# Expert weights loaded and split, and the first batch's norm and gate made, inside the last two attention passes

### Which function is being tuned?

```python
x = x + xattn(layernorm(x), ctx)       # 16 heads, 240 keys and 16 "dca" keys with a softmax of their own
x = x + ffn(layernorm(x))              # below

def ffn(x, gate_W, W1, b1, W2, b2):    # 6 experts, the best 2 of each batch
    gate_logits = einsum('bd,ed->be', x.mean(axis=1), gate_W)
    topk_vals, topk_idx = top_k(softmax(gate_logits), 2)
    topk_vals = topk_vals / topk_vals.sum(axis=-1, keepdims=True)
    h  = gelu(einsum('bsd,bkdf->bksf', x, W1[topk_idx]) + b1[topk_idx][:, :, None, :])   # W1: 6 x 512 x 352
    eo = einsum('bksf,bkfd->bksd', h, W2[topk_idx]) + b2[topk_idx][:, :, None, :]        # W2: 6 x 352 x 512
    return einsum('bk,bksd->bsd', topk_vals, eo)
```

### Which lines change?

A new class holds the constants that both blocks use, the buffers of the experts are allocated over those attention buffers that are free by then (W1's high and low parts over the projections' buffers, W2's low part over the even batches' stacked keys and queries, W2's high part over the odd batches'), and the step "pro" of the expert block is gone. W1 is loaded at the end of "later" and split, both parts, by GpSimd in "last". W2's high parts are made by ScalarE after the probabilities of "last"; its low parts by VectorE, three experts in "tail" and three in the experts' "first". The norm, the transposes and the gate of batch 0 are made in "last". The wait for the last store of the attention block moves to the front of the experts' SyncE program. The core of the diff:

```diff
         with ExitStack() as stack:
-            attention_phase(nc, stack, early, moe, x, ctx, Wq, bq, Wk, bk, Wv, bv, Wdca, bdca, qn_w,
-                            qn_b, kn_w, kn_b, kd_w, kd_b, Wo, bo, x2_dram, vd_dram)
+            even = stacked_buffers(nc, stack, x, ctx, 0)
+        moe.add_second_low(nc, outer)
         with ExitStack() as stack:
-            ffn_phase(nc, stack, moe, x2_dram, gate_W, W1, b1, W2, b2, out)
+            odd = stacked_buffers(nc, stack, x, ctx, 1)
+        moe.add_second_high(nc, outer)
+        with ExitStack() as stack:
+            attention_phase(nc, stack, shared, early, even, odd, moe, x, ctx, Wq, bq, Wk, bk, Wv, bv, Wdca,
+                            bdca, qn_w, qn_b, kn_w, kn_b, kd_w, kd_b, Wo, bo, x2_dram, vd_dram)
+        with ExitStack() as stack:
+            ffn_phase(nc, stack, shared, moe, x2_dram, b2, out)
...
+def stacked_buffers(nc, stack, x, ctx, par):
...
+    if par == 1:
+        with ExitStack() as short:
+            buffers["wkv_raw"] = short.enter_context(nc.sbuf_tensor("wkv_raw", [P, CC, 2 * D], F32))
+    for name, shape, dt in (
+        ("QS", [3 * HD + 4, HP, G, S], F32R), ("KS", [3 * HD + 4, HP, G, TOK], F32R),
+        ("v", [P, NC, D], F32),
+    ):
+        buffers[name] = stack.enter_context(nc.sbuf_tensor(f"{name}{par}", shape, dt))
     return buffers
...
+        self.w1_lo = sb("w1_lo", [P, NE, KC, self.FF], F32R)
...
+        self.w1_hi = sb("w1_hi", [P, NE, KC, self.FF], F32R)
...
+    def add_second_low(self, nc, stack):
+        self.w2_lo = stack.enter_context(nc.sbuf_tensor("w2_lo", [P, self.NE, self.FC, self.D], F32R))
+    def add_second_high(self, nc, stack):
+        self.w2_hi = stack.enter_context(nc.sbuf_tensor("w2_hi", [P, self.NE, self.FC, self.D], F32R))
...
+    def load_first(self, eng, e):
+        eng.dma_start(self.w1_lo[:, e, :, :].bitcast(F32),
+                      self.W1[e].rearrange("(c p) f -> p c f", p=P)).then_inc(self.loaded[e], 16)
+    def load_second(self, eng, e):
+        FC, FR, done = self.FC, self.FR, self.loaded[self.NE + e]
+        eng.dma_start(self.w2_lo[:, e, 0:FC - 1, :].bitcast(F32),
+                      self.W2[e, 0:(FC - 1) * P].rearrange("(c p) n -> p c n", p=P)).then_inc(done, 16)
+        eng.dma_start(self.w2_lo[0:FR, e, FC - 1, :].bitcast(F32),
+                      self.W2[e, (FC - 1) * P:self.FF]).then_inc(done, 16)
...
                 sp.wait_ge(ctx_rdy, B - 1)
                 sp.wait_ge(q_in, STACKED * B)
                 sp.wait_ge(k_in, STACKED * B)
+                wait_evac(sp, "later", "V0", B - 2)
+                wait_evac(sp, "later", "V1", B - 2)
                 moe.load_small(sp)
-                for n in range(EARLY_LOADS):
-                    moe.load(sp, n)
+                for e in range(EARLY_LOADS):
+                    moe.load_second(sp, e)
...
-            if step in WOUT:
+            if step in WOUT and step in ATTN:
                 sp.wait_ge(x2_st, 16 * b)
             if step in ATTN:
                 sp.dma_start(xres[:, :, :], x_t[b]).then_inc(r_ld, 16)
+            if step == "later":
+                for e in range(moe.NE):
+                    moe.load_first(sp, e)
             if step == "last":
-                for n in range(EARLY_LOADS, 2 * moe.NE):
-                    moe.load(sp, n)
+                for e in range(EARLY_LOADS, moe.NE):
+                    moe.load_second(sp, e)
...
+        def moe_constants():
+            wait_evac(pool, "later", "V0", B - 2)
+            wait_evac(pool, "later", "V1", B - 2)
+            pool.wait_ge(q_in, STACKED * B)
+            pool.wait_ge(k_in, STACKED * B)
+            pool.memset(moe.ones[:, :], 1.0).then_inc(moe.const, 1)
+            pool.memset(moe.euler[:, :], EULER).then_inc(moe.const, 1)
+            pool.memset(moe.lg[:, :], LEAST).then_inc(moe.const, 1)
+        def split_first(e):
+            pool.wait_ge(moe.loaded[e], 16)
+            pool.tensor_copy(moe.w1_hi[:, e, :, :], moe.w1_lo[:, e, :, :].bitcast(F32)
+                             ).then_inc(moe.w1_hi_rdy, 1)
+            pool.wait_ge(moe.w1_hi_rdy, e + 1)
+            pool.tensor_tensor(moe.w1_lo[:, e, :, :], moe.w1_lo[:, e, :, :].bitcast(F32),
+                               moe.w1_hi[:, e, :, :].bitcast(F32), ALU.subtract).then_inc(moe.w1_lo_rdy, 1)
+        def moe_row_root():
+            pool.wait_ge(moe.ln_ag, T)
+            pool.tensor_tensor(moe.rs[:, :], moe.mv[:, :, 1], eps_ln[:, :], ALU.add).then_inc(moe.ln_rs, 1)
+            pool.wait_ge(moe.ln_rs, 1)
+            pool.tensor_tensor(moe.rs[:, :], moe.rs[:, :], neg_half[:, 0:T], ALU.pow).then_inc(moe.ln_rs, 1)
+        def moe_power():
+            pool.wait_ge(moe.const, 3)
+            pool.wait_ge(moe.g_pick, 3)
+            pool.tensor_tensor(moe.gd[:, 1:2], moe.euler[:, :], moe.gd[:, 0:1], ALU.pow).then_inc(moe.g_pow, 1)
...
+            if step == "later":
+                moe.load_gate(pool)
+            if step == "last":
+                moe_constants()
+                for e in range(moe.NE):
+                    split_first(e)
+                    if e == moe.NE - 3:
+                        moe_row_root()
...
+            if step == "last":
+                moe_power()
...
+        def moe_transposes(b):
+            pe.wait_ge(moe.xh_rdy, T)
+            for j in range(2):
+                bank = begin(pe, "last", f"FX{j}", b)
+                for k in range(2):
+                    for t in range(T):
+                        last = pe.transpose(bank[:, (k * T + t) * P:(k * T + t + 1) * P],
+                                            moe.xh[:, t, (2 * j + k) * P:(2 * j + k + 1) * P], ident[:, :])
+                last.then_inc(full[u.bank("last", f"FX{j}")], 1)
+        def moe_gate_logits(b):
+            bank = begin(pe, "last", "FG", b)
+            pe.wait_ge(moe.const, 3)
+            pe.wait_ge(moe.gs_rdy, 1)
+            pe.matmul(bank[:, 0:moe.NE], moe.ones[:, :], moe.gsum[:, :], start=True, stop=True
+                      ).then_inc(full[u.bank("last", "FG")], 1)
...
             if attn:
                 shift_transposes(step, b)
+            if step == "last":
+                moe_transposes(b)
...
                 scores_t(b, par, 0)
                 scores_t(b, par, 1)
+            if step == "last":
+                moe_gate_logits(b)
...
+            if step == "last":
+                for j in range(2):
+                    bank = wait_full(act, step, f"FX{j}", b)
+                    act.activation(moe.xT[0][:, 2 * j:2 * j + 2, :],
+                                   bank[:, :].rearrange("p (a n) -> p a n", a=2),
+                                   ACT.Copy).then_inc(moe.x_hi, 1)
...
+            if step == "last":
+                act.preload_act_table_set(GELU_TABLES)
+                for e in range(moe.NE):
+                    if e == moe.NE - 1:
+                        wait_full(act, step, "PV3", b)
+                    act.wait_ge(moe.loaded[moe.NE + e], 32)
+                    for whole, hi in moe.second_parts(e):
+                        act.activation(hi, whole.bitcast(F32), ACT.Copy).then_inc(moe.w2_hi_rdy, 1)
...
+        def moe_row_stats():
+            dve.wait_ge(moe.x_ld, 16)
+            for t in range(T):
+                dve.bn_stats(moe.st6[:, t, :], moe.x[:, t, :]).then_inc(moe.ln_st, 1)
+            dve.wait_ge(moe.ln_st, T)
+            carry_wait(dve, scratch)
+            for t in range(T):
+                dve.bn_aggr(moe.mv[:, t, :], moe.st6[:, t, :]).then_inc(moe.ln_ag, 1)
+        def moe_row_norm():
+            dve.wait_ge(moe.ln_rs, 2)
+            for t in range(T):
+                dve.tensor_scalar(moe.xh[:, t, :], moe.x[:, t, :], moe.mv[:, t, 0:1], moe.rs[:, t:t + 1],
+                                  ALU.subtract, ALU.mult).then_inc(moe.xh_rdy, 1)
+        def moe_gate_sums():
+            NE = moe.NE
+            for j in range(2):
+                dve.wait_ge(moe.x_hi, j + 1)
+                bank = ring[u.bank("last", f"FX{j}")]
+                dve.tensor_reduce(moe.xsum[:, 2 * j:2 * j + 2], bank[:, :].rearrange("p (a n) -> p a n", a=2),
+                                  AX_X, ALU.add).then_inc(moe.xs_rdy, 1)
+            dve.wait_ge(moe.xs_rdy, 2)
+            carry_wait(dve, scratch)
+            dve.wait_ge(moe.g_ld, 16 * KC)
...
+            dve.wait_ge(moe.gm_rdy, 1)
+            dve.tensor_reduce(moe.gsum[:, :], moe.gmul[:, :, :], AX_X, ALU.add).then_inc(moe.gs_rdy, 1)
+        def moe_x_low():
+            for j in range(2):
+                bank = ring[u.bank("last", f"FX{j}")]
...
+        def moe_gate_pick(b):
...
+        def moe_second_low(e):
+            dve.wait_ge(moe.w2_hi_rdy, 2 * (e + 1))
+            for whole, hi in moe.second_parts(e):
+                last = dve.tensor_tensor(whole, whole.bitcast(F32), hi.bitcast(F32), ALU.subtract)
+            last.then_inc(moe.w2_lo_rdy, 1)
...
                     return opening(step, b)
+                for e in range(T):
```

(213 more changed lines are left out.)

187 lines of the change are left out of this document (77 added, 110 removed).

### What did one profiled run look like?

One profiled execution on the slowest core, in us unless ns is written; L12 is line 12 of the kernel. 1 busy time (PEld: TensorE's weight loads), 2 busy tenths in 40 slices (PEclk: granted clock), 3 DMA queues, 4 the chain that ended last, 5 costly groups with the idle time before them and its releaser, 6 DMA issues. The chain is left out here.

```text
span 1046.9 us, 17567 instructions
## 1 busy us (share of the span) xinstructions
PE 926.3 (88%) x5148; PEld 658.4 (63%) x5148; DVE 765.8 (73%) x1723; ACT 595.5 (57%) x1627; POOL 394.5 (38%) x277
## 2 busy tenths in 40 slices
PE   4687998999999999999999995863699999999998
PEld 2354665665665665665665663531689899998997
DVE  6756777777777777777777765425878878788784
ACT  2246877877877877877877876645323223232231
POOL 3963753753753753753753752000000000000000
PEclk9888999999999999999999998786799999999999
DMA  9255446445445445445445435465011111111111
GB/s 273 78 141 141 104 122 145 120 125 136 125 128 133 125 130 135 125 129 137 124 129 126 124 92 145 149 228 179 21 44 58 60 60 60 55 45 60 60 40 41
DMA packets 54588, 116.54 MB, mean 111 GB/s; under 512 B 11992, under 2 KB 20568, under 8 KB 54296
## 3 DMA queue, kind: packets, MB, share of 16 engines
q1 hardware_dynamic: 53416, 115.29, 39.7%
q10 hardware_dynamic: 816, 0.79, 0.3%
q0 software_dynamic: 320, 0.02, 0.2%
HBM read 47.24 MB, written 17.30 MB: 62 GB/s over the span
## 5 line engine op out<-in xcount | busy, mean ns | idle before, releaser
L512 POOL TENSOR_TENSOR vs<-vs,neg_half 128x16 f32<-128x16 f32 x66 | 198.3, 3029 | 197.2 <-DVE vs L994 197.0
L866 ACT ACTIVATE sc<-sc,nm 128x240 f32<-128x240 f32 x512 | 225.7, 456 | 30.8 <-DVE ed L1036 30.7
L1031 DVE TENSOR_REDUCE pm<-sc 128x64 f32<-128x1024 f32 x128 | 156.4, 1222 | 51.6 <-PE sc L696 48.4
L875 ACT ACTIVATE pt<-sc 128x1024 f32<-128x1024 f32 x128 | 124.2, 1024 | 43.6 <-PE sc L717 43.6
L1525 ACT ACTIVATE hb<-hb 128x352 f32<-128x352 f32 x64 | 31.9, 498 | 186.6 <-DVE hb L1581 186.6
L696 PE MATMUL sc<-KS,QS 96*128 96x256 f32 x512 | 99.6, 318 | 33.5 <-ACT sc L866 33.3
L647 PE MATMUL ring<-wq,xT 128*128 128x512 f32 x256 | 120.5, 614 | 9.2 <-ACT xT L843 4.2
L696 PEld LDWEIGHTS sc<-KS,QS 96*128 96x128 f32 x512 | 72.3, 194 | 88.8 <-ACT sc L866 74.2
L749 PE MATMUL ring<-wo,ot 128*128 128x512 f32 x256 | 121.7, 599 | 0.7 <-DVE ot L1092 0.7
L866 ACT ACTIVATION_READ_ACCUMULATOR sc<-sc,nm 128x1 f32 x512 | 116.8, 228 | 0.0
L717 PE MATMUL sc<-QS,KS 100*128 100x256 f32 x512 | 82.3, 304 | 13.0 <-DMA QS<-s_lo 12.2
(11 more groups left out here) (154 smaller groups left out, 1859.6 us busy)
## 6 DMA issues: line engine op xcount, KB each, us to landing
QS<-q_hi SPq DMA_DIRECT2D x128, 128.0 KB, 2.3
KS<-k_hi SPq DMA_DIRECT2D x128, 128.0 KB, 2.3
xin<-in_x_dram SPq DMA_DIRECT2D x16, 512.0 KB, 3.5
QS<-q_lo SPq DMA_DIRECT2D x64, 128.0 KB, 2.3
KS<-k_lo SPq DMA_DIRECT2D x64, 128.0 KB, 2.3
xres<-in_x_dram SPq DMA_DIRECT2D x16, 512.0 KB, 3.2
x_scratch<-xres SPq DMA_DIRECT2D x16, 512.0 KB, 3.9
x<-x_scratch SPq DMA_DIRECT2D x16, 512.0 KB, 3.2
```

What stands on the lines that cost most here:

```text
L512: pool.tensor_tensor(w, w, neg_half[0:rows, :], ALU.pow).then_inc(rstd, 1)
L866: last = act.activation(s, s, ACT.Exp, bias=nm[:, t, h:h + 1], accum_out=den[:, t, h:h + 1])
L875: act.activation(pt[g % 2][:, (p % 2) * 2:(p % 2) * 2 + 2, :], sc[p % 2][:, :, :], ACT.Exp).then_inc(sc_evac[p % 2], 1)
L1031: dve.tensor_reduce(pieces, s.rearrange("p h (c n) -> p h c n", n=DCA), AX_X, ALU.max, negate=True).then_inc(g_max, 1)
```

### What were the times without the change?

| | |
|---|---|
| measured, median of 3 | 1048.54 us |
| the profiled execution's own time | 1048.71 us |
| its span in the profile | 1046.9 us |
| PE busy | 926.3 us, 88% |
| VectorE busy | 765.8 us, 73% |
| ScalarE busy | 595.5 us, 57% |
| GpSimd busy | 394.5 us, 38% |

### What happened to the run time?

The edit saved 1.6% of the run time.

The changed kernel takes 1029.5 us (median of 4 runs, 1028.81 to 1032.6) against 1048.39 us of the kernel before: a ratio of 0.9835, with a 95% interval of 0.9813 to 0.9857. The profiled execution took 1032.6 us and has a span of 1030.8 us, so it is the longest of the four; a second trace of the same kernel, shown in the experiments, has a span of 1027.4 us.

What follows compares the result with a forecast made beforehand. The prediction took a serial setup, not TensorE, to bound the kernel where the change acts. A transition of 15 + 11.4 = 26.4 us against 47.7 gains 21 us: 1048.5 - 21 = 1027.5 us, range 1023 to 1034.

Steps and rivals of the forecast that it cites:

- The new length of the transition: Experts' block start to batch 1's start: 15 + 11.4 = 26.4 us against 47.7, a gain of 21 us.
- The first term: Experts' block start to batch 0's second product: about 15 us, with cold-clock first product and VectorE's three low parts.
- The second term: From batch 0's second product to batch 1's start: the old 764.59 - 753.18 = 11.4 us remain.
- The attention block was to end near 717, as before: End of "last": probabilities end at 703.3, about 11.5 us of ScalarE follow, 1.5 us are lost; end near 717.
- the statistics between the group maxima: Norm's statistics for batch 0, on the path in "last": about 1.5 us lost.
- thought free because GpSimd was idle: W1's twelve operations go to GpSimd, nearly idle from 658.6 to the end of "last": 30 to 40 us, done by about 700.
- GpSimd at 5 to 6.6 us per expert: W1's split in "last": 3.3 us for 1408 elements plus 1.6 to 3.3 for the copy, 30 to 40 us in all.
- the row root: On GpSimd behind the fourth W1 split, expected near 685, about when "last" wants it.
- The way in which the prediction saw the change losing: GpSimd slow beside VectorE: 14 us per split, row root at 715, "last" stalls 27 us, 1055 us; chance of slower 0.03.
- ScalarE's table load and W2's high parts at about 11.5 us: After the probabilities of "last" end at 703.3: table load and six W2 high parts, 1.05 plus some 0.6 us each.

### Why was the prediction right in the sum, and where its steps failed?

**The main cause.** The gain is serial setup behind the barrier between the two blocks that no longer stands there. From the start of the experts' block to the start of batch 1's first product the kernel before needed 47.7 us and the changed one 26.9 us, 20.8 us less, while the measured time fell by 18.9 us (1048.39 to 1029.5), and by 17.0 us (1047.4 to 1030.39) when both kernels were measured again on one chip. With W1's split put back behind the barrier alone the kernel took 1033.56 us, and with the norm and gate of batch 0 put back alone 1035.76 us. With both put back it took 1044.27 us, against 1030.39 us of the changed kernel on the same chip: these two hold 13.9 of 17.0 us. The remaining 3.1 us come with what was left changed in that run: the earlier splits of W2, the constants, the moved wait for the last store and the layout of the buffers. They were not told apart further.

**The new length of the transition: right as a sum, its terms off.** The transition is the stretch from the start of the experts' block to batch 1. The prediction put it at 15 us to the second product of batch 0 and 11.4 us from there, 26.4 us in all. The trace has 17.0 and 9.9 us, 26.9 in all. That the sum came out within 0.5 us is luck, as one term was 2.0 us too short and the other 1.6 us too long. The first term missed that the load of batch 1's rows was issued right behind the 1.5 MB broadcast of b2: it landed 8.66 us after its issue, and VectorE stood 2.96 us. With the two loads exchanged that wait vanished, the second product came 14.5 us after the block's start, and the stretch fell from 26.9 to 24.4 us. The second term was taken from the kernel before, where TensorE's granted clock was 0.55 in the 4 us from the start of the second product (1.00 is 2.4 GHz) and its first six matmuls took 2.92 us. In the changed kernel the clock was 1.00 there and the six took 1.63 us. The stretches, before and after (the granted clock is the figure behind the busy times of the five engines):

```profile
753.00:757.00 4.00, 3.82 (x14) 3.14 (x15) 3.32 (x8) 1.60 (x4) 0.00 (x0) 0.55 0.26 98
```

```profile
740.00:743.00 3.00, 2.67 (x16) 2.35 (x17) 3.00 (x6) 2.04 (x5) 0.00 (x0) 1.00 0.03 4
```

**The attention block was to end near 717, as before: this step failed.** The changed kernel began the experts' block at 723.29 in the first trace of the changed kernel and at 719.97 in the second, against 716.89. Some of the first figure is that trace's own, as it was 1.8 us late already at the shift rows of the pass before the last. From the issue of the shift rows (`QS<-s_hi`) in the pass before the last to that in the last pass the changed kernel needed 44.5 and 44.1 us in its two traces and the old one 40.3. Of these 4 us, about 1.5 are the statistics between the group maxima (1.27 + 0.15 + 0.24 us of VectorE), which the prediction had. The rest it did not have: W1's split on GpSimd, thought free because GpSimd was idle, stopped VectorE. Two small operations of 64 elements on the path, 0.20 us each before, took 0.77 and 3.09 us and ended within 0.1 us of the GpSimd instruction beside them. With only GpSimd's sixth split held back until VectorE had normalised batch 0 they took 0.20 and 0.19 us, and the stretch fell to 41.9 us. With that and the exchange of loads together the kernel took 1025.53 us against 1030.39. The two costs are thus 4.9 us together, and their shares weren't resolved by the medians of each alone (1028.4 and 1029.29 us). From the shift rows to the last store the changed kernel needed another 1.0 to 1.5 us more (26.2 and 26.7 against 25.2), which the prediction did not have either; its cause is open.

**GpSimd at 5 to 6.6 us per expert, and the row root (the power that the norm of batch 0 needs) near 685: right on the time it was wanted, too high per expert.** Each expert took 1.35 + 3.17 us, and at 682.03 GpSimd had waited 3.15 us for VectorE's statistics. The way in which the prediction saw the change losing, a GpSimd slowed beside VectorE, pointed at the right pair of engines with the wrong loser: GpSimd kept its pace in "last", and VectorE, on the critical path there, was the one to wait.

**ScalarE's table load and W2's high parts at about 11.5 us, ending with the attention block: about right, and harmless.** After the probabilities they took 1.28 + 8.91 = 10.2 us in the trace and ended at 721.1, beside the output projection, whose last bank VectorE finished at 720.6; none of them is a piece of the chain that ended last.

**What the prediction did not name.** The way from the last store to the next block went from 3.8 to 2.7 us, probably because the wait for that store moved; no run tested it. And from batch 1 to the end all traces of changed kernels take 280.5 to 280.8 us where the one before takes 282.3; the matmuls of the first product take 325 ns on average in both. About half of the difference lies between one batch's load of rows and the next, where it took 18.48 to 18.50 and 18.63 to 18.65 us in turn before (18.22 the first time), and 18.43 to 18.51 after. Its cause is open. In the second trace of the changed kernel the parts come to 19.4 us: 20.8, 1.1 and 1.7 gained in the transition, at the last store and behind it, 3.8 and 1.0 lost in the two stretches of the last pass, and 0.6 gained ahead of them. The spans differ by 19.5 (1046.9 - 1027.4).

### What carries over to other kernels?

Price a setup that moves into an earlier pass by the stretch it frees behind the barrier, and put back each piece alone and all together: here some 3 to 4 and 5 to 6 us alone were 13.9 us together. Part of W1's split, put back alone, ran beside the last store (1.9 us of it), and each piece alone covered the wait for batch 1's rows, which could be covered only once. An idle GpSimd is not free work: look at which VectorE instructions of the critical chain would run beside its long ones, and place the long ones where VectorE waits anyway. When a prologue that hid loads is taken away, check the order of the loads in the queue, as the one first needed may now stand behind a large one that nobody wants yet.

### What did the runs show of the hardware that was not expected?

- Here VectorE and GpSimd stopped one another to the end of an instruction. Caught beside GpSimd's copies and subtractions, VectorE's small operations in SBUF (a conversion and a bit operation, 64 elements each) took 3.09, and 0.77 and 1.18 us, in place of 0.20, and each ended within 0.1 us of the GpSimd instruction. VectorE's reductions of the scores from PSUM took 1.21 us beside the same splits (683.96 to 685.17) and 1.22 to 1.23 without. The other way round, GpSimd's power of two elements took 1.74 us in place of 0.73 while VectorE subtracted W2's parts:

```profile
734.32 1.81 DVE L1737 TENSOR_TENSOR w_lo<-w_lo,w_hi 128x1024 fp32r<-128x1024 f32 x2
734.35 1.74 POOL L1588 TENSOR_TENSOR f_rs<-f_rs,neg_half 128x2 f32<-128x2 f32 x1
```

  The Trainium skill, page "SBUF — State Buffer", section "Who interferes with whom", says that a VectorE instruction with two inputs in SBUF contends with a GpSimd instruction that reads SBUF. This row agrees: 1.74 us for 0.73.
- The load of 512 KB of rows landed 8.66 us after its issue when 1.5 MB had been issued 0.4 us before it, where the profile's page has a median of 3.2 us for that load. With the rows issued first VectorE did not wait for them.
- TensorE's granted clock at the start of batch 0's second product was 1.00 with the rows of batch 1 loaded first, and 0.59 with the sixth split held back as well, after the same wait of 1.88 us for VectorE; this cost 1.0 us on six matmuls (2.69 against 1.65). 1.00 is 2.4 GHz.
